# The last four attention tiles of a fused attention and expert kernel, run beside the combination of the expert rows

## What was changed

The loops of turns end after tile and unit 59 (MIXED = 60). Units 60 to 63 follow as turns of expert work alone. Then attention tiles 60 to 63 run, and 30 of the 32 groups of the combination, those of tiles 0 to 59, are dealt out over them, 7, 8, 7 and 8 to a tile; the last two groups come at the end. A group's work is now shared: ACT multiplies the second expert row by its weight in place, POOL adds it to xn_all, and DVE does one multiply-add for each tile instead of two. The four buffers of gathered rows move from the attention's scratch to a new tile `side`, to `hf`, and to `xg` with `ysb`, which now lie together; the stores move from ACT's DMA queue to SP's. The products and first-tile masks of the turns stay, written as functions; the piece of expert weights that was loaded and split once too often in the last turn is gone, and so is the hidden product of a unit 64. Cut to its core:

```diff
+    LATE = 4
+    MIXED = NT - LATE
+    assert 2 <= LATE < UE
...
-        xg = sb("xg", [P, US, D])
+        xy = sb("xy", [P, 2, US, D])
+        xg, ysb = xy[:, 0], xy[:, 1]
+        side = sb("side", [P, 2, 2 * TOPK * D])
...
+        def gath(g):
+            rows = (side[:, 0], side[:, 1], hf[:, :, :].rearrange("p s r -> p (s r)"),
+                    xy[:, :, :, :].rearrange("p s n d -> p (s n d)"))[g % OUT]
+            return rows.rearrange("p (n k d) -> p n k d", k=TOPK, d=D)
...
+        def groups_of(t):
+            k, ready = t - MIXED, MIXED // GT
+            return range(k * ready // LATE, (k + 1) * ready // LATE)
+        LAST = range(MIXED // GT, GROUPS)
...
+            def gather_rows(g):
+                if g >= OUT:
+                    sp.wait_ge(s["combined"], g - OUT + 1)
+                sp.dma_start(gath(g), expert_t[:, g * GT:(g + 1) * GT, :, :]).then_inc(gathered[g % OUT], 16)
+            def store_out(g):
+                sp.wait_ge(s["combined"], g + 1)
+                sp.dma_start(ot[:, g * GT:(g + 1) * GT, :], ost[:, g % OUT]).then_inc(stored[g % OUT], 16)
+            load_x(MIXED)
             sp.wait_ge(s["y_stored"], 16 * US * NT)
-            sp.wait_ge(s["acc_done"], NT + 1)
-            with sp.Fori(0, NT // GT // OUT) as go:
-                for r in range(OUT):
-                    sp.wait_ge(s["combined"], go * OUT + r + 1)
-                    sp.dma_start(gath[:, r], expert_t[:, bass.ds((go * OUT + r) * GT, GT), :, :]
-                                 ).then_inc(gathered[r], 16)
+            for g in range(OUT):
+                gather_rows(g)
+            for t in range(MIXED, NT):
+                for n, g in enumerate(groups_of(t)):
+                    if n == 6 and t + 1 < NT:
+                        load_x(t + 1)
+                    store_out(g)
+                    if g + OUT < GROUPS:
+                        gather_rows(g + OUT)
+            for g in LAST:
+                store_out(g)
+                if g + OUT < GROUPS:
+                    gather_rows(g + OUT)
...
+            for u in range(MIXED, NT):
+                next_places(u)
+                expert_rows(u)
+                if u + 2 < NT:
+                    wait("gT_ps", u + 2)
+                    gather(u + 2, base0)
+            def add_scaled(g):
+                wait("scaled", (g + 1) * GT)
+                if g in LAST:
+                    wait("acc_done", min((g + 1) * GT, NT) + 1)
+                nc.gpsimd.tensor_tensor(xn_all[:, g * GT:(g + 1) * GT, :], xn_all[:, g * GT:(g + 1) * GT, :], gath(g)[:, :, 1, :],
+                                        ALU.add).then_inc(s["summed"], 1)
+            for t in range(MIXED, NT):
+                gs = list(groups_of(t))
+                keys_and_x(t)
+                for g in gs[:4]:
+                    add_scaled(g)
+                if t + 1 < NT:
+                    rms_norm(t + 1, base0)
+                for g in gs[4:]:
+                    add_scaled(g)
+                if t + 2 < NT:
+                    stage(t + 2)
+            for g in LAST:
+                add_scaled(g)
...
+            for u in range(MIXED, NT - 1):
+                rows_hi(u + 1)
+                for q in range(4):
+                    gelu(u + 1, q)
...
+            def scale_rows(g):
+                act.wait_ge(gathered[g % OUT], (g // OUT + 1) * 16)
+                for n in range(GT):
+                    tile = g * GT + n
+                    copy(gath(g)[:, n, 1, :], gath(g)[:, n, 1, :], scale=wtop[:, 1, tile:tile + 1]).then_inc(s["scaled"], 1)
+            nc.scalar.activation(warm[:, :], minus_half[:, :], ACT.Exp)
+            for t in range(MIXED, NT):
+                gs = list(groups_of(t))
+                for g in gs[:4]:
+                    scale_rows(g)
+                exponentials(t)
+                for g in gs[4:6]:
+                    scale_rows(g)
+                keep_l(t)
+                for g in gs[6:]:
+                    scale_rows(g)
+                attention_hi(t)
+                if t + 1 < NT:
+                    keep_q(t + 1)
+            for g in LAST:
+                scale_rows(g)
...
+                if u + 1 < NT:
+                    rows_lo(u + 1)
+                expert_evicted(u)
+                if u + 1 < NT:
+                    for q in range(4):
+                        split(u + 1, q)
...
+            def combine(g):
+                dve.wait_ge(s["summed"], g + 1)
+                if g >= OUT:
+                    dve.wait_ge(stored[g % OUT], (g // OUT) * 16)
+                for n in range(GT):
+                    tile = g * GT + n
+                    last = V.scalar_tensor_tensor(ost[:, g % OUT, n, :], gath(g)[:, n, 0, :], wtop[:, 0, tile:tile + 1],
+                                                  xn_all[:, tile, :], ALU.mult, ALU.add)
+                last.then_inc(s["combined"], 1)
 
             for r in range(2):
-                dve.wait_ge(raw_loaded[r], 16 * 2 * (NE + 1))
-            for r in range(OUT):
-                stage_weights(r, r)
-            with dve.Fori(0, NT // GT // OUT) as go:
-                for r in range(OUT):
-                    g = go * OUT + r
-                    dve.wait_ge(gathered[r], (go + 1) * 16)
-                    dve.wait_ge(s["combined"], g + 1)
-                    dve.wait_ge(stored[r], (go + 1) * 16)
-                    for n in range(GT):
-                        last = V.scalar_tensor_tensor(ost[:, r, n:n + 1, :], gath[:, r, n, 0:1, :], wst[:, r, 0, n:n + 1],
-                                                      xn_all[:, bass.ds(g * GT + n, 1), :], ALU.mult, ALU.add)
-                    last.then_inc(s["dve_step"], 1)
-                    dve.wait_ge(s["dve_step"], g * 2 + (base + 1))
-                    for n in range(GT):
-                        last = V.scalar_tensor_tensor(ost[:, r, n, :], gath[:, r, n, 1, :], wst[:, r, 1, n:n + 1],
-                                                      ost[:, r, n, :], ALU.mult, ALU.add)
-                    last.then_inc(s["dve_step"], 1)
-                    dve.wait_ge(s["dve_step"], g * 2 + (base + 2))
-                    stage_weights(g + OUT, r)
+                dve.wait_ge(raw_loaded[r], 16 * 2 * NE)
+            for t in range(MIXED, NT):
+                gs = list(groups_of(t))
+                maxima(t)
+                if t + 1 < NT:
+                    bias_qk(t + 1)
+                for g in gs[:2]:
+                    combine(g)
+                if t + 1 < NT:
+                    square_sums(t + 1)
+                for g in gs[2:4]:
+                    combine(g)
+                weights_low(t)
+                inverse_sums(t)
+                weights_high(t)
+                attention_rows(t)
+                for g in gs[4:6]:
+                    combine(g)
+                attention_lo(t)
+                residual(t)
+                if t + 1 < NT:
+                    keep_k(t + 1)
+                    values(t + 1)
+                if t + 2 < NT:
+                    hi_lo_x(t + 2)
+                for g in gs[6:]:
+                    combine(g)
+            for g in LAST:
+                combine(g)
...
+            pe.wait_ge(s["xT_ready"], MIXED + 2)
+            for u in range(MIXED, NT):
+                if u + 1 < NT:
+                    transpose_rows(u + 1)
+                expert_pair(u, NE - 1)
+                if u + 1 < NT:
+                    pe.wait_ge(s["gT_ready"], u + 2)
+                    for q in range(4):
+                        hidden(u + 1, q)
+            for t in range(MIXED, NT):
+                scores(t, False)
+                if t + 1 < NT:
+                    pe.wait_ge(s["v_ready"], t + 1)
+                    project_qk(t + 1)
+                transpose_exp(t, 0)
+                transpose_exp(t, 1)
+                transpose_sums(t)
+                if t + 1 < NT:
+                    pe.wait_ge(s["qk_biased"], t + 2)
+                else:
+                    pe.wait_ge(s["v_ready"], t + 1)
+                values_product(t)
+                if t + 2 < NT:
+                    pe.wait_ge(s["y_evicted"], NT + 1)
+                    transpose_x(t + 2)
+                if t + 1 < NT:
+                    pe.wait_ge(s["l_kept"], t + 1)
+                    transpose_qk(t + 1)
+                project_out(t)
+                if t + 1 < NT:
+                    pe.wait_ge(s["acc_done"], t + 2)
+                    project_v(t + 1)
...
```

More of the change, by code:

```diff
@@ L373, in _, with expert_rows @@
             base0 += 2
[L375 to L389, removed]
+            def expert_rows(u):
+                wait("y_free", u + 1)
+                wait("y_evicted", u + 2)
                 for n in range(US):
@@ L393, in turn, with next_places, keys_and_x @@
                         in_=ysb[:, n, :], in_offset=None).then_inc(s["y_stored"], 16)
+            def next_places(u):
+                if not (isinstance(u, int) and u == 0):
+                    wait("y_stored", u * (16 * US))
```

(183 more changed lines are left out.)

212 lines of the change are left out of this document (63 added, 149 removed).

## What the kernel has to compute

```python
def layer(x):                                   # x: (8, 1024, 256) float32
    xn = layernorm(x)
    return x + attention(xn) + experts(xn)

def attention(xn):                              # 16 heads of 16, window of 64 keys, causal
    q, k, v = xn @ wq + bq, xn @ wk + bk, xn @ wv + bv
    q, k = rmsnorm(q, qn_w), rmsnorm(k, kn_w)
    scores = where(invalid, -inf, q @ k.T / 4)
    # "fitness" of a row is computed from its softmax and its log added to the whole row:
    # a constant for a row, which the softmax takes out again
    return softmax(scores) @ v @ wo + bo

def experts(xn):                                # 8192 rows, 8 experts, 2 choices for each row
    vals, idx = top_k(xn @ Wr.T, 2); w = softmax(vals)
    order = argsort(idx.reshape(-1)); rev = order // 2
    chunks = xn[rev].reshape(8, 2048, 256)      # equal chunks, one for each expert
    eo = gelu(chunks @ W1) @ W2                 # 256 -> 1024 -> 256
    return zeros.at[rev].add(eo * w.reshape(-1)[order])
```

## Where the time went without the edit

| | before |
|---|---|
| median of 3 runs | 1625.0 us (1624.1 to 1625.44) |
| the profiled execution's own time | 1624.81 us |
| its span | 1623.1 us |
| busy over the span | PE 1447.5 us (89%), DVE 1225.8 (76%), ACT 1047.1 (65%), POOL 970.7 (60%) |
| last two of 40 slices: DVE, DMA, PEclk in tenths | 7 7, 9 9, 5 5 |
| POOL issues of expert_rows (L391), mean | 1101 ns, two a turn |
| POOL issues of xg (L362), mean | 1095 ns, two a turn |
| expert_rows loads to scratch | 32 of 512 KB |

### Profiler output for the unedited kernel

How to read it: one execution, slowest core, us unless ns; L and a number is a source line. 1 busy time by engine, 2 the same in 40 slices (tenths; PEclk the granted TensorE clock), 3 DMA queues, 4 the chain that set the end, 5 groups by cost and what they waited for, 6 DMA issues and landing times.

```text
span 1623.1 us, 41574 instructions
## 1 busy us (share of the span) xinstructions
PE 1447.5 (89%) x14155; PEld 1289.4 (79%) x14156; DVE 1225.8 (76%) x2337; ACT 1047.1 (65%) x3191; POOL 970.7 (60%) x899
## 2 busy tenths in 40 slices
PE   4939799999999999999999999999999999999800
PEld 2426599888998899889988998899989988998800
DVE  6789777777777777777778777877787778777777
ACT  3600377776778677777777777877777777777700
POOL 3320167777766766676767766677667666666600
PEclk9979899999999999999999999999999999999955
DMA  5630111110112101211111111111111111111299
GB/s 156 225 98 0 43 33 32 58 59 29 32 30 74 32 32 32 84 32 32 32 58 58 32 32 58 45 32 32 58 55 32 32 58 58 32 32 58 55 316 304
DMA packets 70079, 105.10 MB, mean 65 GB/s; under 512 B 7720, under 2 KB 51248, under 8 KB 70064
## 3 DMA queue, kind: packets, MB, share of 16 engines
q1 hardware_dynamic: 48880, 62.43, 12.0%
q0 software_dynamic: 12480, 34.10, 7.1%
q10 hardware_dynamic: 8704, 8.39, 1.5%
HBM read 71.33 MB, written 33.55 MB: 65 GB/s over the span
## 4 chain that ended last, share of the span: by engine, by line
PE 59%; issue 14%; DVE 14%; DMA 5%; POOL 4%; ACT 2%; DVEq 1%; POOLq 0%; SPq 0%; ACTq 0%
PE ffn_ps L831 17%; PE hidden_ps L932 16%; PE attn_ps L831 7%; PE scores_ps L992 5%; DMA xg<-normed_rows,toks 4%; PE attn_ps L1016 3%; PE scores_ps L977 2%; DVE nmax L740 2%; POOL expert_rows L391 2%; PE hidden_ps L918 2%; PE scores_ps L1006 1%; PE hidden_ps L904 1%; DVE raw L812 1%; DVE scratch L708 1%; PE scores_ps L924 1%
## 5 line engine op out<-in xcount | busy, mean ns | idle before, releaser
L493 ACT ACTIVATE scratch<-scores_ps,nmax 128x128 f32<-128x128 f32 x1024 | 358.2, 406 | 14.1 <-DVE nmax L740 14.0
L343 POOL TENSOR_TENSOR rms<-rms,minus_half 128x32 f32<-128x32 f32 x65 | 354.9, 5461 | 5.4
L932 PE MATMUL hidden_ps<-gTh,w1h 128*128 128x256 f32 x1040 | 315.2, 303 | 2.7 <-issue 2.7
L831 PE MATMUL ffn_ps<-w2h,hh 128*128 128x256 f32 x1024 | 289.5, 283 | 5.9 <-DVE hl L641 5.9
L932 PE MATMUL hidden_ps<-gTl,w1h 128*128 128x256 f32 x1040 | 291.9, 281 | 0.0
L932 PE MATMUL hidden_ps<-gTh,w1l 128*128 128x256 f32 x1040 | 291.6, 280 | 0.0
L831 PE MATMUL ffn_ps<-w2h,hl 128*128 128x256 f32 x1024 | 283.8, 277 | 0.0
L831 PE MATMUL ffn_ps<-w2l,hh 128*128 128x256 f32 x1024 | 283.8, 277 | 0.0
L493 ACT ACTIVATION_READ_ACCUMULATOR scratch<-scores_ps,nmax 128x1 f32 x1024 | 252.5, 247 | 0.0
L468 ACT ACTIVATE hf<-hidden_ps 128x512 f32<-128x512 f32 x260 | 155.3, 597 | 142.5 <-PE hidden_ps L932 135.7
L932 PEld LDWEIGHTS hidden_ps<-gTh,w1h 128*128 128x128 f32 x1040 | 197.2, 190 | 15.8 <-issue 15.8
(11 more groups left out here) (155 smaller groups left out, 3257.8 us busy)
## 6 DMA issues: line engine op xcount, KB each, us to landing
raw<-in_L_ffn_W_dram SPq DMA_DIRECT2D x36, 512.0 KB, 4.3
scratch<-expert_rows SPq DMA_DIRECT2D x32, 512.0 KB, 5.3
scratch<-in_L_attn_x_dram SPq DMA_DIRECT2D x16, 512.0 KB, 3.6
normed_rows<-xn_all SPq DMA_DIRECT2D x16, 512.0 KB, 6.3
xres<-in_L_attn_x_dram SPq DMA_DIRECT2D x64, 128.0 KB, 2.6
out_dram<-raw ACTq DMA_DIRECT2D x32, 256.0 KB, 5.5
xg<-normed_rows,toks POOLq DMA_INDIRECT x132, 3.1
expert_rows<-ysb,places POOLq DMA_INDIRECT x128
```

What stands on the lines that cost most here:

```text
L343: step(nc.gpsimd.tensor_tensor(rms[:, :], rms[:, :], minus_half[:, :].to_broadcast([P, 2 * H]), ALU.pow), base)
L493: ex = nc.scalar.activation(e_sb[:, u, :], S[:, jj, ag * P:(ag + 1) * P], ACT.Exp, bias=nmax[:, u:u + 1], accum_out=lsum[:, u:u + 1])
L831: last = MM(dst, a(c), b(c), start=(start and c == 0 and k == 0), stop=(stop and c == n - 1 and k == 2))
L932: return MM(HB[:, q % 2, (f % 2) * UNIT:(f % 2 + 1) * UNIT], (w1h, w1l, w1h)[k][:, c, f * P:(f + 1) * P], (gTh, gTh, gTl)[k][:, c, :], sta ...
```

## Measured

Run time went up by 1.1%.

The changed kernel takes 1644.04 us (median of 4 runs, 1643.3 to 1645.49) against 1625.22 us of the kernel before, run beside it: ratio 1.0114, 95% interval 1.0097 to 1.0132. It is slower by 18.8 us. The forecast had the direction and a range that holds the time, but only half of the size.

What follows compares the result with a forecast made beforehand. Before, PE's order bound the turns and DMA the combination; after, four attention tiles in a row would set the combination's length. 1625 - 28 (turns) + 39 (combination) = 1636 us; likeliest 1634, range 1610 to 1653 us.

Steps and rivals of the forecast that it cites:

- That the kernel gets slower: Whole kernel: slower by over 0.2% given chance 0.62, within 0.2% 0.08, faster by over 0.2% 0.3.
- The turns: Last four turns: 83 us of old turns replaced by expert-only turns of 55 us in all, saving 28 us.
- The landing: Expert-only turn: the gathered rows land in 5 us, the last part of a gathering turn's estimated 17 us chain.
- The tile: Mixed attention tiles: own chain about 22 us with hand-overs, 27 us with groups, 108 us for four.
- the price of the insertion: Mixed tiles: DVE's multiply-adds for four groups (about 1 us each) and ACT's gather wait lengthen 22 us to 27.
- its exponentials: Attention tile's own chain: exponentials take 9.5 us of about 22 us.
- the forecast's sum of 11 us lost: Whole kernel: 28 us saved in the turns, 39 us lost in the combination, 1625 us becoming 1636 us.
- The likeliest time: Whole kernel: likeliest 1634 us, beside a sum of 1636 us.
- The ends: Around the mixed tiles: first gathers, last two groups and final store take 12 us.
- DMA's floor no longer binds: Mixed stage: DMA's floor of 72 us for 30 groups no longer sets its length, forecast at 120 us.
- Half clock as a way to 1650 us: Thin tiles: PE granted half clock, as in the combination before, would bring 1650 us; no separate chance given.
- The other side, 1614 us: Mixed tiles: gathers never late, insertions fall into waits, 22 us a tile, 1614 us; no separate chance given.

## Afterwards

### Why the prediction was right in direction and short by half

**The main cause.** The change saves 30.3 us in the last four turns and loses 46.8 us by laying four attention tiles over the combination; another 3.4 us lie in turns of the same content, where runs of the same code scatter by as much. The combination before took 81.4 us. The four tiles with nothing beside them took 77.1 us, and with 30 groups beside them 117.6 us: the insertion costs 40.5 us, and that is why the overlay does not pay. Each engine runs in program order, so every group's scaling, add and multiply-add stands in line with a step of the tile, and a late group holds up the tile on three engines; the late tile in turn frees the group's buffer late. The tiles and the shared combination take about 153 us one after the other (1664.7 us for the whole kernel) and 128 us together. To break even, the overlay would have had to save some 19 us more.

**That the kernel gets slower: right, by the forecast mechanism.** It said that old turns save less than a chain of late tiles costs, because groups in program order lengthen each tile. The run without groups beside the tiles, at 77.1 against 117.6 us, shows that the groups lengthen them.

**The turns: the saving was right, partly by luck.** Forecast were 83 us for the old turns, 55 for the expert-only ones, and 28 us saved. Measured were 90.3, 60.0 and 30.3 us. The 90.3 us hold 6.5 us behind the last residual, of which the first gather waited 4.4 us for surplus work of VectorE; the forecast put that at nothing. The chain of an expert-only turn was the forecast one: second product, eviction, two scatters, two gathers, landing; the turns that gather took 19.1 and 17.8 us, not 17. The landing took 2.9 us, not 5. What was not in the forecast is the clock: with pauses of some 4.6 us between the products the granted clock fell to 0.88 of full in the mean, and the second products took 6.6, 7.8 and 7.05 us, not 5.5. With idle matmuls in the pauses it was 0.97, and the stretch to the first maxima took 57.5 us, against 61.8 in the changed kernel and 58.9 to 62.1 in all six kernels without them. The Trainium skill says the same of pauses ("TensorE: Matmul & The Clock Gate", section "HAM oscillation"): idle stretches between short bursts send the clock back to half; the trace agrees, with 0.88 against 1.00 in the full turns.

**The tile: the step that failed is the price of the insertion.** Forecast were 22 us for a bare tile and 27 us with groups, so 5 us for the insertion. Measured were 19.3 us and 29.4 us, so 10 us. The two errors partly cancelled: 108 us forecast for four tiles, 117.6 measured. The bare tile was put too long mainly by its exponentials: the forecast added two rows of ScalarE, 5.6 and 3.9 us, to 9.5 us, but the instructions of the two rows overlap, and the 16 exponentials took 5.7 us. Against the forecast's sum of 11 us lost, the bare tiles took 11 us less, the insertion 20.5 us more, the ends 1.4 us less, the turns saved 2.3 us more, and the scatter added 3.4: about 20 us in the spans. The likeliest time was put another 2 us below that sum without a reason.

For the insertion the forecast counted the multiply-adds at their own duration and one wait for gathers. It left out four things.
- GpSimd's add, 1.3 us a group, stands ahead of the multiply-add and of GpSimd's work for the next tile. With it cut to one column the tiles were 10.2 us shorter in all.
- Part of that is mutual exclusion with VectorE: multiply-adds that read two operands in SBUF took 42.2 us beside the adds. With one operand from PSUM they took 27.5 us, and the tiles were 3.6 us shorter, which the times cannot tell from nothing. That is not all of the exclusion: the attention's own step from lT to at, which reads two operands in SBUF too, took 1.02 us where it takes 0.43 with the adds cut, and 1.36 us with the multiply-adds moved to PSUM. By the Trainium skill ("SBUF — State Buffer", section "SBUF: two separate sides") the two engines share a port pair as an exclusive lock, against VectorE's operations with two SBUF inputs; the trace agrees, with a pair of multiply-adds at 2.54 us beside an add and 0.87 alone.
- The wait for gathered rows on ScalarE, 52.3 us in all, mostly does not go with the bytes: with an eighth of them 37.9 us stayed, and the tiles were 5.7 us shorter. A gather then still took 2.4 us to land, against 4.4 to 5.0, and it is asked for late, as its buffer is freed late.
- Four buffers for seven or eight groups mean two fillings in a tile. With ten groups a third one came into the chain, and a tile took 40.5 us, against 28.9 in the same three tiles of the changed kernel and 20.5 with none.

Cutting the add and cutting the bytes, each alone, gave 10.2 and 5.7 us of the 40.5; the 3.6 us of the multiply-adds are part of what the add costs. The two were not cut together. What neither accounts for is put down here to the in-order coupling of scaling, multiply-add and refill with the tile's steps, and in the first tile to the 12.7 us from its maxima to its exponentials, behind units that must first be stored. That is read from the order and the chain of waits; no run kept the groups of a tile and moved them to other places among its steps. How that rest divides stays open: taking the first tile's groups away and giving them to the others freed the first tile, but made the kernel 25 us slower.

**The ends.** Forecast 12 us for the first gathers, the last two groups and the final store; 1.8 us ahead of the first maxima and 8.8 us behind the last residual were measured, but the wait for the first gathers lies inside the first tile, which took 30.8 us to its residual against 15.7 us bare.

**"DMA's floor no longer binds": right.** DMA was busy 0.62 of the time in the mixed stage and 0.93 in the whole combination before.

**Half clock as a way to 1650 us.** It came, with 0.64 in the tiles, but bare tiles at 0.73 took only 19.3 us, less than the forecast without it. Its price beside the groups stays open, as the idle matmuls that raised it to 0.82 themselves came into the chain; TensorE was busy 53.3 us in the mixed stage and 47.6 in the bare one, so by these two figures it is an estimated 6 us of the 40.5 at most.

**The other side, 1614 us,** supposed gathers that are never late and insertions that fall into waits. The tile's waits were there, VectorE was busy 79 of 119 us, but the groups did not fall into them.

### What to carry to other kernels

Before two stages are laid over each other, price each alone, and ask what the overlay can hide at best and which queue of buffers crosses it: here a chain of dependent steps (77 us) and a transfer-bound stream (81 us before) met on the same in-order engines, and 25 us were hidden. Count how often the ring must be refilled between two steps of the chain, since a refill that falls into the chain costs a transfer and three engines' hand-overs: 5 us a group here between 7.7 and ten groups a tile, against 1.1 us a group below. A saving elsewhere (here 30 us) is kept only if the stage that was moved still finds something to hide behind.

### What the runs showed of the hardware

- The shared combination alone, with GpSimd, ScalarE and VectorE dividing the work, ran at DMA share 0.90 and 313 GB/s, against 0.93 and 307 GB/s with VectorE alone. It took 74 us against 81, but four of its 32 gathers had landed before: sharing gains next to nothing where DMA is that full.
- The exclusion between VectorE and GpSimd goes by operands: the same multiply-add, beside the same adds, took 582 to 981 ns in the mean with two operands in SBUF and 473 ns with one of them in PSUM. The lock then fell on another VectorE instruction with two operands in SBUF, 1362 ns for 128x256 against 425 ns without the adds.
- A gather of 64 KB over 16 partitions landed 2.4 us after its issue, one of 512 KB over 128 partitions 4.4 to 5.0 us after, both in the median: an eighth of the bytes took half of the time.
- The two ScalarE instructions of an exponential (the activation and the read of its accumulator) overlap: the 32 instructions of 16 exponentials add up to 9.5 us in the rows and took 5.7 us in the chain.
